# Score masks of two banks as four quarter-array products, and one wait for two maxima

## The chip, the core and the metric

The kernel runs on one core of a Trainium2 chip. The metric is the device time of one execution in microseconds, the median of several runs. [...]

## The reference

A pre-LN block over 32 sequences of 512 tokens, 256 wide: attention with 16 heads of 16, in which a query sees itself and the 63 keys before it, then an RWKV channel mix.

```
x = x + attn(layernorm(x))     # q, k = rmsnorm(proj(x)); v = proj(x)
    scores = q @ k.T * scale;  allowed = (key <= query) & (query - key < 64)
    out = softmax(where(allowed, scores, -inf)) @ v  ->  @ wo.T + wo_b
x = x + ffn(layernorm(x))      # xr, xk mix each token with the one before
    out = sigmoid(xr @ W_r.T) * (square(relu(xk @ W_k.T)) @ W_v.T)
```

## The kernel before

One call of `body` works on several sequences at once: it transposes the input of sequence s+2 (`lead`), projects q, k and v of s+1 (`front`), does attention of s (`attend`) and the channel mix of s-1 (`ffn`). `schedule` writes three bodies and one with all four parts, then a loop over 14 pairs of full bodies, then the last three. The order on every engine is written out by hand.

Scores are computed twice. Scores A (`scores_a`, stage n = 0 to 15) serve only to find each query's maximum: bank n holds, for 128 queries of token tile t = n // 4, four heads by 128 keys. PSUM bank n % 4 of `bank_a` = (`bank_s0`, `bank_s1`, `bank_o0`, `bank_o1`) takes it, so a bank comes round every fourth n. The mask comes first, as a product of `ident_b` with `mask_a`: two matmuls of 512 columns, each on 64 output rows (L980; `mask_a[0]` for the first tile, `mask_a[1]` for the others). Eight score matmuls add to it (L988), for four heads and two windows of 64 queries. VectorE reduces the bank to four maxima (`maximum`, L700), which counts up `max_ready`. From n = 4 on TensorE waits for `max_ready` at each bank's mask, up to maximum n - 4.

Scores B (`scores_b`, mask L1004, scores L1010) come later, transposed, with the negative maximum as rows of the operands, and go through ScalarE's exp to the product with v.

Between the banks of scores A stand other steps of TensorE: a q/k projection (`project_qk`, L911 and six L938) after n = 4 and n = 10, a v projection (`project_v`, six L952) after n = 7 and n = 13, a last q/k projection after the loop, and after n = 3 the transposes of LN2's output (`transposes(xn2, k, ...)`, L915, four for each k; they read `xn2`, which lies in `kact`). The transposed maxima (L1107) follow the last projection. VectorE does, beside the 16 maxima, a sum of squares (L688) and the clip of a projection's result (`clip`, L679) after maximum 4 and after maximum 10.

Of the kernel before, what the change touches and what calls it, by code (L numbers as in the profile page):

```python
# [16 lines left out]
WINDOW = 64  # L17
P = 128
TILES = L // P
KT = D // P  # L20
# [36 lines left out]
def past(count):  # L57

    return not isinstance(count, int) or count > 0
# [9 lines left out]
def build(nc, x, wqkT, wvT, woP, wrT, wkT, wfT, bqk, bo, bv, qn, kn, mu, out):  # L69
    ctx = ExitStack()  # L70
    with ctx:
        def sb(name, shape, dt=FP32):
            return ctx.enter_context(nc.sbuf_tensor(name, shape, dt))
# [4 lines left out]
        def sem(name):  # L78
            return ctx.enter_context(nc.semaphore(name))
# [24 lines left out]
        ident_b = sb("ident_b", [P, P], BF16)  # L104
        mask_a = [sb(f"mask_a{i}", [P, 4, P], BF16) for i in range(2)]
# [39 lines left out]
        xn2 = kact[:, :, :].rearrange("p k (a d) -> p (k a) d", d=D)  # L145
# [16 lines left out]
        bank_a = bank_s + bank_o  # L162


        def sems(*names):
            return [sem(n) for n in names]
# [4 lines left out]
        stack_loaded = [[sem(f"stack_loaded{i}{j}") for j in range(2)] for i in range(2)]  # L171
# [7 lines left out]
        qk_clipped, sumsq_ready, qkn_ready, rest_ready, max_ready, neg_rest_ready, neg2_ready = sems(  # L179
            "qk_clipped", "sumsq_ready", "qkn_ready", "rest_ready", "max_ready", "neg_rest_ready",  # L180
            "neg2_ready")
# [11 lines left out]
        bo_done, x2T_done, k_done, r_done, kv_done = sems("bo_done", "x2T_done", "k_done", "r_done", "kv_done")  # L193

        CONSTS = 12
        BANKS = TILES * HEADS // 4

        STACK_LOADS = 16 * 2 * len(Q_SLOTS)
# [705 lines left out]
        def _(pe):  # L904
# [8 lines left out]
            def transposes(xn, k, done):  # L913
                for t in range(TILES):
                    last = nc.tensor.transpose(bank_t[k][:, P * t:P * t + P], xn[:, t, P * k:P * k + P],  # L915
                                               ident[:, :])
                last.then_inc(done, 1)
# [7 lines left out]
            def project_qk(s, f, t):  # L925

                if past(count := f.after(TILES, t)):
                    pe.wait_ge(qk_clipped, count)
                if t == 0:
                    if past(count := s.after(TILES, 0)):  # L930
                        pe.wait_ge(x1_ready, count)
                    if past(count := s.after(TILES, -TILES - 2)):
                        pe.wait_ge(kvr_ready, count)
                    pe.wait_ge(xT_lo_ready, f.after(KT, KT))
                add_bias(bank_p[0][:, :], 0, 2 * D)
                for k in range(KT):
                    for x_half, w_half in ((xT_hi, w_qk_hi), (xT_hi, w_qk_lo), (xT_lo, w_qk_hi)):
                        last = nc.tensor.matmul(  # L938
                            bank_p[0][:, :], x_half[:, k, P * t:P * t + P], w_half[:, k, :], start=False,
                            stop=(k == KT - 1 and x_half is xT_lo))  # L940
                last.then_inc(qk_done, 1)
# [13 lines left out]
                            stop=(k == KT - 1 and x_half is xT_lo))  # L955
                last.then_inc(v_done, 1)

            def scores_a(s, n):

                q, k = q_st[s.parity], k_st[s.parity]  # L960
                t, c = n // 4, n % 4
                dst = bank_a[n % 4]


                if n < 2:
                    if past(count := s.after(BANKS, 0)):
                        pe.wait_ge(prob_ready, count)
                elif n == 2:
                    if past(count := s.after(TILES, 0)):
                        pe.wait_ge(x1_ready, count)  # L970
                elif n == 3:
                    if past(count := s.after(TILES, 0)):
                        pe.wait_ge(o_turned, count)
                    if past(count := s.after(TILES, -TILES - 1)):
                        pe.wait_ge(kvr_ready, count)
                else:
                    pe.wait_ge(max_ready, s.after(BANKS, n - 3))
                for half in range(2):
                    rows = slice(WINDOW * half, WINDOW * half + WINDOW)
                    nc.tensor.matmul(dst[rows, :], ident_b[:, rows],  # L980
                                     mask_a[min(t, 1)][:, :, :].rearrange("p h k -> p (h k)"),
                                     start=True, stop=False, skip_group_check=True)
                for j in range(4):
                    for half in range(2):
                        h, i = 4 * c + j, 2 * t + half
                        lo = max(0, WINDOW * (i - 1))
                        hi = WINDOW * (i + 1)
                        last = nc.tensor.matmul(  # L988
                            dst[WINDOW * half:WINDOW * half + WINDOW, P * (j + 1) - (hi - lo):P * (j + 1)],
                            q[0:STACK, h, WINDOW * i:hi], k[0:STACK, h, lo:hi],  # L990
                            start=False, stop=True, skip_group_check=True)
                last.then_inc(a_done, 1)
# [81 lines left out]
            def body(s, lead, front, attend, ffn):  # L1074
# [4 lines left out]
                for n in range(BANKS):  # L1079

                    if attend:
                        if n % (BANKS // 2) == 0:
                            pe.wait_ge(stack_loaded[s.parity][2 * n // BANKS], s.after_half(STACK_LOADS, STACK_LOADS))
                        scores_a(s, n)
                    if ffn and n == 3:
                        pe.wait_ge(xn2_ready, g.after(TILES, TILES))

                        if front:
                            pe.wait_ge(xT_lo_ready, f.after(KT, KT))
                        else:  # L1090
                            pe.wait_ge(relu_ready, g.after(KT, 0))
                            if attend:
                                pe.wait_ge(part0_ready, s.after(TILES, TILES))
                                pe.wait_ge(rest_ready, s.after(TILES, TILES))
                        for k in range(KT):
                            transposes(xn2, k, x2T_done)
                    if front and n in QK_AT:
                        project_qk(s, f, QK_AT.index(n) + 1)
                    if front and n in V_AT:
                        project_v(s, f, V_AT.index(n) + 1)  # L1100
# [28 lines left out]
                for n in range(BANKS):  # L1129
# [12 lines left out]
                    if attend and n % 4 == 3 and n > 4:  # L1142

                        t = n // 4 - 1
# [37 lines left out]
            token_product(bank_p[0][:, 0:D], lambda k: kact[:, k, 0:P], w_o, False, bo_done)  # L1182
            pe.wait_ge(bo_ready, 1)
            schedule(pe, body)


# [37 lines left out]
```

## Time and profile before

| | us |
|---|---|
| median of 3 runs | 1733.19 (1731.89 to 1735.48) |
| the profiled execution | 1731.6 |
| its span, first to last instruction | 1729.8 |
| TensorE busy (matmul) | 1640.7 (95%) |
| VectorE busy | 1276.8 (74%) |
| ScalarE busy | 1074.4 (62%) |
| GpSimd busy | 931.1 (54%) |

The mean granted clock of TensorE is 0.984. [...] A row of the timeline may merge several instructions that follow each other; its second number then reaches from the first start to the last end.

### The profile page before, as it was taken

The page shows a single profiled execution, that of the slowest core. Times are in us where ns is not written, and L with a number is a line of the kernel's source. Part 1 is how long each engine was busy: PE and PEld are TensorE (multiplying, and loading weights), DVE is VectorE, ACT ScalarE, POOL GpSimd, SP SyncE. Part 2 cuts the span into 40 slices and gives each one's busy share as a digit, 9 for nine tenths or more (in the row PEclk, how much of TensorE's full clock was granted, in tenths as well). Part 3 has the DMA queues.
Part 4 walks back from the last instruction along what each step waited for, and adds up shares of the span by engine and source line. Part 5 has one row for each costly group of instructions (what it writes and reads, how often), then busy time and mean ns, then how long its engine had stood idle before and what let it go on. Part 6 is the DMA issues. An engine that isn't in the chain of part 4 may idle for free.

```text
span 1729.8 us, 59588 instructions
## 1 busy us (share of the span) xinstructions
PE 1640.7 (95%) x22661; PEld 1228.0 (71%) x22661; DVE 1276.8 (74%) x2970; ACT 1074.4 (62%) x2081; POOL 931.1 (54%) x892
## 2 busy tenths in 40 slices
PE   1589999999999999999999999999999999999985
PEld 1457777777777777777777777777777777777764
DVE  3677877777877777787777778877777787777752
ACT  0456666667666666766666676666667666666642
POOL 5235556556555655555655555565556556555433
PEclk9799999999999999999999999999999999999997
DMA  2332244333334433323443323344332334433220
GB/s 67 82 82 70 81 110 112 100 92 88 83 90 112 112 100 88 93 77 94 112 112 97 94 82 83 97 112 112 88 98 82 84 101 111 113 88 94 74 60 25
DMA packets 265086, 157.93 MB, mean 91 GB/s; under 512 B 16034, under 2 KB 264611, under 8 KB 264868
## 3 DMA queue, kind: packets, MB, share of 16 engines
q1 hardware_dynamic: 264868, 154.47, 33.2%
q8 instruction: 204, 3.34, 0.8%
q14 instruction: 14, 0.11, 0.0%
HBM read 35.40 MB, written 16.78 MB: 30 GB/s over the span
## 4 chain that ended last, share of the span: by engine, by line
PE 93%; POOL 3%; DVE 2%; issue 1%; DMA 1%; ACT 1%; SPq 0%; POOLq 0%; DVEq 0%; ACTq 0%
PE bank_p L922 13%; PE bank_o L1030 10%; PE bank_p L938 10%; PE bank_s L1004 9%; PE bank_s L1010 7%; PE bank_o L922 7%; PE bank_p L952 6%; PE bank_t L1053 5%; PE bank_s L980 4%; PE bank_o L988 4%; PE bank_t L915 4%; PE bank_t L1046 4%; PE bank_o L980 3%; PE bank_s L988 3%; PE bank_p L911 2%
## 5 line engine op out<-in xcount | busy, mean ns | idle before, releaser
L593 ACT ACTIVATE prob<-bank_s 128x512 f32<-128x512 f32 x512 | 305.1, 596 | 124.1 <-PE bank_s L1010 120.7
L1010 PEld LDWEIGHTS bank_s<-q_st,k_st 99*128 99x128 bf16 (+1 forms) x4096 | 188.5, 100 | 80.2 <-issue 27.3
L387 POOL TENSOR_TENSOR parts<-rest,parts 128x512 bf16<-128x512 f32 x128 | 150.6, 1177 | 108.6 <-ACT parts L531 108.6
L1010 PE MATMUL bank_s<-q_st,k_st 99*128 99x64 bf16 (+1 forms) x4096 | 207.3, 194 | 0.0
L1004 PE MATMUL bank_s<-mask_b,ident_b 128*128 128x512 bf16 x512 | 199.6, 390 | 4.9 <-DMA q_st<-neg_p 4.8
L466 ACT ACTIVATE v_own<-bank_p 128x256 f32<-128x256 f32 x128 | 48.4, 378 | 224.4 <-PE bank_p L952 224.4
L700 DVE TENSOR_REDUCE smax<-bank_s 128x4 f32<-128x512 f32 x256 | 166.5, 682 | 15.0 <-PE bank_s L988 15.0
L700 DVE TENSOR_REDUCE smax<-bank_o 128x4 f32<-128x512 f32 x256 | 166.3, 681 | 13.6 <-PE bank_o L988 13.6
L425 POOL TENSOR_SCALAR rstd<-mv 128x4 f32<-128x4 f32 x32 | 7.3, 230 | 312.1 <-DVE mv L666 312.1
L377 POOL TENSOR_SCALAR x_in<-x_in,mv,rstd 128x256 f32<-128x256 f32 x128 | 156.0, 1226 | 0.2 <-POOL rstd L427 0.2
L393 POOL TENSOR_TENSOR xT_lo<-x2T,xT_hi 128x512 fp32r<-128x512 f32 x64 | 75.4, 1180 | 134.9 <-ACT xT_hi L613 134.9
L477 ACT ACTIVATE sq<-qk 128x512 f32<-128x512 f32 x128 | 138.9, 1085 | 1.4 <-DVE qk L679 1.4
L714 DVE STREAM_TRANSPOSE o_tok<-bank_o 128x512 f32<-128x512 f32 x128 | 90.3, 705 | 61.7 <-PE bank_o L1030 61.7
L400 POOL TENSOR_TENSOR x<-x,gate 128x256 f32<-128x256 f32 x128 | 89.6, 731 | 69.5 <-DVE kact L670 57.5
L938 PE MATMUL bank_p<-w_qk_hi,xT_hi 128*128 128x512 f32 x256 | 126.8, 495 | 0.0
L679 DVE TENSOR_SCALAR qk<-bank_p 128x512 f32<-128x512 f32 x128 | 88.2, 689 | 51.3 <-PE bank_p L938 48.1
L757 DVE SCALAR_TENSOR_TENSOR rest<-bank_t,qk_scale,parts 128x256 f32<-128x256 f32 x128 | 60.6, 474 | 71.8 <-ACT parts L527 71.0
L738 DVE TENSOR_TENSOR x<-x,bank_p 128x256 f32<-128x256 f32 x96 | 40.0, 417 | 95.8 <-PE bank_p L922 95.8
L988 PEld LDWEIGHTS bank_o<-k_st,q_st 96*64 96x64 bf16 x2048 | 95.3, 110 | 21.4
L980 PE MATMUL bank_o<-mask_a,ident_b 128*64 128x512 bf16 x512 | 108.1, 389 | 0.0
L988 PE MATMUL bank_o<-k_st,q_st 96*64 96x128 bf16 (+1 forms) x2048 | 107.8, 215 | 0.0
L1030 PE MATMUL bank_o<-prob,v_mix 128*17 128x64 f32 x4096 | 107.4, 223 | 0.0
(137 smaller groups left out, 4537.6 us busy)
## 6 DMA issues: line engine op xcount, KB each, us to landing
q_st<-parts SPq DMA_DIRECT2D x384, 128.0 KB, 2.6
k_st<-parts SPq DMA_DIRECT2D x384, 128.0 KB, 2.6
x_in<-x SPq DMA_DIRECT2D x32, 512.0 KB, 4.0
x<-x SPq DMA_DIRECT2D x32, 512.0 KB, 3.9
out<-x SPq DMA_DIRECT2D x32, 512.0 KB, 2.9
q_st<-neg_p SPq DMA_DIRECT2D x96, 16.0 KB, 2.1
x2T<-wqkT SPq DMA_DIRECT2D x1, 512.0 KB
xr<-wvT SPq DMA_DIRECT2D x1, 256.0 KB
```

The lines of the kernel that those rows point to most:

```text
L377: nc.gpsimd.tensor_scalar(x_in[:, t, :], x_in[:, t, :], mv1[:, t, 0:1], rstd1[:, t:t + 1], ALU.subtract, ALU.mult).then_inc(xn1_ready, 1)
L387: nc.gpsimd.tensor_tensor(parts[:, 2, :, P * t:P * t + P], rest[t % 2][:, :, :], parts[:, 1, :, P * t:P * t + P], ALU.subtract).then_inc(p ...
L477: nc.scalar.activation(sq[t % 2][:, :].rearrange("p (g h r) -> p g r h", r=HD, h=GROUP), qk[:, t, :].rearrange("p (g r h) -> p g r h", r=H ...
L593: nc.scalar.activation(prob[n % 3][:, :, :].rearrange("p h q -> p (h q)"), bank_s[n % 2][:, :], ACT.Exp).then_inc(prob_ready, 1)
L700: nc.vector.tensor_reduce(smax[:, t, 4 * c:4 * c + 4], bank_a[n % 4][:, :].rearrange("p (h k) -> p h k", h=4), AX.X, ALU.max).then_inc(max ...
L922: last = nc.tensor.matmul(dst, lhs(k), w[:, k, :], start=(first and k == 0), stop=(k == KT - 1))
L938: last = nc.tensor.matmul(bank_p[0][:, :], x_half[:, k, P * t:P * t + P], w_half[:, k, :], start=False, stop=(k == KT - 1 and x_half is xT ...
L980: nc.tensor.matmul(dst[rows, :], ident_b[:, rows], mask_a[min(t, 1)][:, :, :].rearrange("p h k -> p (h k)"), start=True, stop=False, skip_ ...
L988: last = nc.tensor.matmul(dst[WINDOW * half:WINDOW * half + WINDOW, P * (j + 1) - (hi - lo):P * (j + 1)], q[0:STACK, h, WINDOW * i:hi], k[ ...
L1004: nc.tensor.matmul(dst[:, :], ident_b[:, :], mask_b[min(i, 1)][:, :, :].rearrange("p h q -> p (h q)"), start=True, stop=False, skip_group_ ...
L1010: last = nc.tensor.matmul(dst[P - (hi - lo):P, WINDOW * j:WINDOW * j + WINDOW], k[0:ROWS, h, lo:hi], q[0:ROWS, h, WINDOW * i:hi], start=Fa ...
L1030: last = nc.tensor.matmul(cells[:, quad // 2, quad % 2, 2 * (i % 2):2 * (i % 2) + 2, :], v[:, t, h, :], prob[n % 3][:, j, :], start=True, ...
```

## The change

For the first token tile (n = 0 to 3) the mask comes as before. From n = 4 on, the masks of banks n and n+1 come in together at every even n, by the new `masks_a`: four matmuls of 64 rows by 64 output rows, each with a tile position of its own. The rows 0 to 63 of `ident_b` and `mask_a[1]` feed bank n, the rows 64 to 127 bank n+1. (The two halves of `mask_a[1]` are alike, by its construction.)

The waits for `max_ready` at the masks go. In their place stands, at odd n from 5 to 13, a wait ahead of the last two of the bank's eight score matmuls, for the maxima up to n - 2; for the first pair the wait stands between the two groups of LN2's transposes, or in n = 3 where a body has no channel mix. The wait for the loaded stack moves from ahead of the mask to behind it.

```
+            def masks_a(n):
+                for half in range(2):
+                    for bank in range(2):
+                        src, rows = slice(WINDOW * bank, WINDOW * bank + WINDOW), slice(WINDOW * half, WINDOW * half + WINDOW)
+                        nc.tensor.matmul(bank_a[(n + bank) % 4][rows, :], ident_b[src, src],
+                                         mask_a[1][src, :, :].rearrange("p h k -> p (h k)"),
+                                         start=True, stop=False, skip_group_check=True,
+                                         tile_position=(WINDOW * bank, WINDOW * half))
...
-                else:
-                    pe.wait_ge(max_ready, s.after(BANKS, n - 3))
-                for half in range(2):
...
+                if t == 0:
+                    for half in range(2):
...
+                elif n % 2 == 0:
+                    masks_a(n)
+                if n % (BANKS // 2) == 0:
+                    pe.wait_ge(stack_loaded[s.parity][2 * n // BANKS], s.after_half(STACK_LOADS, STACK_LOADS))
                 for j in range(4):
+                    if j == 3 and n % 2 and (3 if not ffn else 5) <= n < BANKS - 1:
+                        pe.wait_ge(max_ready, s.after(BANKS, n - 1))
...
-                        if n % (BANKS // 2) == 0:
-                            pe.wait_ge(stack_loaded[s.parity][2 * n // BANKS], s.after_half(STACK_LOADS, STACK_LOADS))
-                        scores_a(s, n)
+                        scores_a(s, n, ffn)
...
-                        for k in range(KT):
-                            transposes(xn2, k, x2T_done)
+                        transposes(xn2, 0, x2T_done)
+                        if attend:
+                            pe.wait_ge(max_ready, s.after(BANKS, 2))
+                        transposes(xn2, 1, x2T_done)
```

TensorE around LN2's transposes in a body with all four parts, before. `bank_t` takes the transposes, `bank_s0` is the bank of n = 4:

```order
L915 MATMUL bank_t0<-ident,kact 128x128 [waits xT_lo_ready,xn2_ready]
L915 MATMUL bank_t0<-ident,kact 128x128 x3
L915 MATMUL bank_t1<-ident,kact 128x128 x4
L977 REGISTER_ALU
L980 MATMUL bank_s0<-mask_a1,ident_b 64x512 [waits max_ready]
L980 MATMUL bank_s0<-mask_a1,ident_b 64x512
L988 MATMUL bank_s0<-k_st0,q_st0 64x128 x8
```

and the same place after the change (in it the masks of pairs are L963, those of the first tile L989, the scores L1004):

```order
L915 MATMUL bank_t0<-ident,kact 128x128 [waits xT_lo_ready,xn2_ready]
L915 MATMUL bank_t0<-ident,kact 128x128 x3
L1111 REGISTER_ALU
L915 MATMUL bank_t1<-ident,kact 128x128 [waits max_ready]
L915 MATMUL bank_t1<-ident,kact 128x128 x3
L963 MATMUL bank_s0<-mask_a1,ident_b 64x512
L963 MATMUL bank_s1<-mask_a1,ident_b 64x512
L963 MATMUL bank_s0<-mask_a1,ident_b 64x512
L963 MATMUL bank_s1<-mask_a1,ident_b 64x512
L1004 MATMUL bank_s0<-k_st0,q_st0 64x128 x8
```

The wait for maxima moved from the mask of n = 4 into the transposes, and the mask of n = 5 (`bank_s1`) came forward to n = 4.

TensorE from n = 6 to the v projection, before:

```order
L980 MATMUL bank_o0<-mask_a1,ident_b 64x512 [waits max_ready]
L980 MATMUL bank_o0<-mask_a1,ident_b 64x512
L988 MATMUL bank_o0<-k_st0,q_st0 64x128 x8
L977 REGISTER_ALU
L980 MATMUL bank_o1<-mask_a1,ident_b 64x512 [waits max_ready]
L980 MATMUL bank_o1<-mask_a1,ident_b 64x512
L988 MATMUL bank_o1<-k_st0,q_st0 64x128 x8
L952 MATMUL bank_p1<-w_v_hi,xT_hi 128x256 [waits v_ready]
```

and after the change:

```order
L963 MATMUL bank_o0<-mask_a1,ident_b 64x512
L963 MATMUL bank_o1<-mask_a1,ident_b 64x512
L963 MATMUL bank_o0<-mask_a1,ident_b 64x512
L963 MATMUL bank_o1<-mask_a1,ident_b 64x512
L1004 MATMUL bank_o0<-k_st0,q_st0 64x128 x8
L1004 MATMUL bank_o1<-k_st0,q_st0 64x128 x6
L999 REGISTER_ALU
L1004 MATMUL bank_o1<-k_st0,q_st0 64x128 [waits max_ready]
L1004 MATMUL bank_o1<-k_st0,q_st0 64x128
L952 MATMUL bank_p1<-w_v_hi,xT_hi 128x256 [waits v_ready]
```

The wait that stood at the masks of n = 8 and n = 9, behind the v projection, now stands ahead of it, in the scores of n = 7.

## Rows read from the trace of the kernel before

**Rows 1.** The page, part 4: the chain that ended last, shares of the span

```profile
PE 93%; POOL 3%; DVE 2%; issue 1%; DMA 1%; ACT 1%; SPq 0%; POOLq 0%; DVEq 0%; ACTq 0%
```

**Rows 2.** Busy time by stretch: us, each engine's busy time, granted clock, DMA

```profile
840.80:891.60 50.80, 50.67 (x710) 37.94 (x708) 39.22 (x93) 33.42 (x65) 28.64 (x27) 1.00 0.35 93
```

**Rows 3.** Waits: who for whom, us in total, times, longest

```profile
PEld bank_s L980 <- DVE smax L700: 0.4, 1, 0.4
```

**Rows 4.** Timeline of TensorE in one body: start, us, what

```profile
845.45 1.09 PE L915 MATMUL bank_t<-ident,kact 128*128 128x128 f32 x8
846.47 0.41 PE L980 MATMUL bank_s<-mask_a,ident_b 128*64 128x512 bf16 x2
...
848.19 0.39 PE L938 MATMUL bank_p<-w_qk_lo,xT_hi 128*128 128x512 f32 x1
848.41 0.40 PE L938 MATMUL bank_p<-w_qk_hi,xT_lo 128*128 128x512 f32 x1
848.74 0.41 PE L980 MATMUL bank_s<-mask_a,ident_b 128*64 128x512 bf16 x2
...
849.65 0.38 PE L980 MATMUL bank_o<-mask_a,ident_b 128*64 128x512 bf16 x2
849.87 0.39 PE L988 MATMUL bank_o<-k_st,q_st 96*64 96x128 bf16 x8
850.19 0.39 PE L952 MATMUL bank_p<-w_v_hi,xT_hi 128*128 128x256 f32 x1
850.42 0.28 PE L952 MATMUL bank_p<-w_v_lo,xT_hi 128*128 128x256 f32 x1
...
850.89 0.28 PE L952 MATMUL bank_p<-w_v_hi,xT_lo 128*128 128x256 f32 x1
851.10 0.41 PE L980 MATMUL bank_s<-mask_a,ident_b 128*64 128x512 bf16 x2
...
852.23 0.39 PE L988 MATMUL bank_o<-k_st,q_st 96*64 96x128 bf16 x8
...
853.92 0.40 PE L938 MATMUL bank_p<-w_qk_hi,xT_lo 128*128 128x512 f32 x1
...
858.99 0.40 PE L938 MATMUL bank_p<-w_qk_hi,xT_lo 128*128 128x512 f32 x1
```

**Rows 5.** Timeline of VectorE in the same body

```profile
844.88 1.28 DVE L700 TENSOR_REDUCE smax<-bank_s 128x4 f32<-128x512 f32 x2
846.08 1.28 DVE L700 TENSOR_REDUCE smax<-bank_o 128x4 f32<-128x512 f32 x2
...
848.85 0.69 DVE L679 TENSOR_SCALAR qk<-bank_p 128x512 f32<-128x512 f32 x1 [0.31 <-PE bank_p L938]
849.46 0.68 DVE L700 TENSOR_REDUCE smax<-bank_s 128x4 f32<-128x512 f32 x1
```

**Rows 6.** Timeline of TensorE in scores B, first and later blocks

```profile
814.98 0.38 PE L1004 MATMUL bank_s<-mask_b,ident_b 128*128 128x512 bf16 x1
815.29 0.44 PE L1010 MATMUL bank_s<-q_st,k_st 99*64 99x64 bf16 x8
...
819.14 0.39 PE L1004 MATMUL bank_s<-mask_b,ident_b 128*128 128x512 bf16 x1
819.37 0.40 PE L1010 MATMUL bank_s<-q_st,k_st 99*128 99x64 bf16 x8
```

**Rows 7.** Timelines of VectorE and TensorE in the last sequence's scores A

```profile
1656.43 1.27 DVE L700 TENSOR_REDUCE smax<-bank_s 128x4 f32<-128x512 f32 x2
...
1657.76 0.41 PE L980 MATMUL bank_s<-mask_a,ident_b 128*64 128x512 bf16 x2
```

**Rows 8.** Timelines of ScalarE and GpSimd in the body of rows 4

```profile
846.27 1.09 ACT L547 ACTIVATE x2T<-bank_t 128x512 f32<-128x512 f32 x2 [0.39 <-PE bank_t L915]
...
847.78 2.04 POOL L355 TENSOR_TENSOR rest<-x2T 128x512 f32<-128x512 f32 x2
...
859.95 0.59 ACT L564 ACTIVATE neg_p<-bank_s 16x512 bf16<-16x512 f32 x1 [1.06 <-PE bank_s L1107]
```

More of the change, by code:

```diff
@@ L956, in project_v, with scores_a @@
                 last.then_inc(v_done, 1)
-            def scores_a(s, n):
+            def masks_a(n):
[6 more added lines that the diff above has]
+                                         tile_position=(WINDOW * bank, WINDOW * half))
+            def scores_a(s, n, ffn):
                 q, k = q_st[s.parity], k_st[s.parity]
@@ L975, in scores_a @@
                         pe.wait_ge(kvr_ready, count)
-                else:
-                    pe.wait_ge(max_ready, s.after(BANKS, n - 3))
-                for half in range(2):
[L979 to L982, printed above, removed]
+                if t == 0:
+                    for half in range(2):
+                        rows = slice(WINDOW * half, WINDOW * half + WINDOW)
+                        nc.tensor.matmul(dst[rows, :], ident_b[:, rows],
+                                         mask_a[0][:, :, :].rearrange("p h k -> p (h k)"),
+                                         start=True, stop=False, skip_group_check=True)
+                elif n % 2 == 0:
+                    masks_a(n)
+                if n % (BANKS // 2) == 0:
+                    pe.wait_ge(stack_loaded[s.parity][2 * n // BANKS], s.after_half(STACK_LOADS, STACK_LOADS))
                 for j in range(4):
+                    if j == 3 and n % 2 and (3 if not ffn else 5) <= n < BANKS - 1:
+                        pe.wait_ge(max_ready, s.after(BANKS, n - 1))
                     for half in range(2):
```

## The prediction

> **What bounds the kernel now.** I read the page's first part and its chain of waits, then the waits, then one body of the loop on TensorE and VectorE side by side. TensorE makes up 93% of the chain that ended last [rows 1]. A body of the loop takes 50.80 us, and in such a stretch TensorE is busy for 50.67 us at a granted clock of 1.00 [rows 2]. So every nanosecond between two starts on TensorE counts, and each of the 32 sequences pays it. The reader is to see two more things. First, TensorE hardly ever waits for the maxima now: the score masks did so once in the whole run, for 0.4 us [rows 3]. Second, VectorE is close behind it. In the stage of scores A it works through maxima, sums of squares and clips one after the other and idles only a few tenths of a us at a time [rows 5]. A wait for a maximum that is moved forward in TensorE's order can therefore become real.
>
> I call T0 the start of the last matmul of the projection at n=4, 848.41, and T1 that of the one at n=10, 853.92; that of the projection after the loop is 858.99 [rows 4]. From T0 to T1 are 5.51 us, from T1 to the third 5.07 us.
>
> **What the change removes.** The two half-width mask matmuls of a bank start together and hold TensorE for 0.22 us, 849.65 to 849.87 [rows 4]. A pair of banks now pays 0.44 us. The four quarter-array matmuls sit in four different corners of the array and, if all four stream at once, take the time of one, 0.22 us. That takes 0.22 us off each of the six pairs of a sequence, 1.32 us.
>
> **What it adds on TensorE: changes of tile form.** No row of this trace has a matmul on 64 of the array's rows, so the price of going between quarter tiles and the half-width tiles of the scores is not shown. The nearest rows are changes between full and half width. The half-width masks after a projection start 0.33 us after the last projection matmul, where projection matmuls follow each other in 0.22 us (848.19, 848.41, 848.74) [rows 4]: 0.11 us extra. The first scores B of a sequence, on 64 output columns, start 0.31 us after their mask, where the full-width ones of later blocks start after 0.23 us [rows 6]: 0.08 us extra. I take 0.10 us for each change. The bounds are nothing (if four quarters and two halves can follow each other as masks and scores of one width do now) and 0.15 us (half of the 0.30 us that the V projection at n=7 costs by entering and leaving: 1.45 us from the masks of n=7 to those of n=8, less 0.44 for bank 7 and 0.70 for six matmuls at 0.117, the pitch from 850.42 to 850.89) [rows 4]. Where the masks of a pair follow full-width work (pairs 4/5, 8/9 and 14/15) a change stood there already, and only the one on leaving is new. Pairs 6/7, 10/11 and 12/13 stand between scores and get two. That is 3 + 6 = 9 new changes, 0.9 us.
>
> [...]
>
> **What it adds on TensorE: earlier waits.** How long a release takes is seen in the last sequence, where VectorE sets the pace: the second maximum of 1656.43 + 1.27 ends at 1657.70, and the masks that waited for it start at 1657.76 [rows 7], 0.06 us.
>
> At n=5 the wait before the last two score matmuls asks for four maxima. They were ready at 846.08 + 1.28 = 847.36 [rows 5], and n=5 comes after 848.7. It costs nothing. The waits at n=9 and n=11 ask for maxima 0 to 7 and 0 to 9; TensorE has a V projection or a q/k projection ahead of them, and the maxima are over before that. Nothing either.
>
> At n=7 the wait asks for six maxima, so for maximum 5. VectorE does sum of squares 0 and clip 1 ahead of it. Clip 1 can't start before the projection at n=4 is done: 848.85, then maximum 5 from 849.46 to 850.14 [rows 5]. TensorE is released at 850.20, that is T0 + 1.79. It gets there, without the masks of n=5 and with one block for 6/7, at T0 + 0.33 + 0.22 + 0.22 + 0.22 + 0.17 + two changes of 0.10 = T0 + 1.36. It stands for 0.43 us (0.63 if changes are free). So nothing that is saved or paid between T0 and this wait matters. Behind the waiting matmul stand the V projection and banks 8 to 10. Counting on from T0 + 1.79: the rest of bank 7 and the change to V 0.15 (0.32 from 849.87 to 850.19 for eight matmuls, less six at 0.028) and V with its change back 0.91 (850.19 to 851.10) give 2.85; the mask block 0.22 and a change 0.10; scores 8 and 9 0.44; change, block, change 0.42, which is 4.03; from the start of scores 10 to T1 1.69 (852.23 to 853.92). T1 is T0 + 5.72, against 5.51 before: **0.21 us longer** (0.09 shorter with free changes).
>
> From T1 on the same happens at n=13, which asks for maximum 11, behind clip 2: 1.79 + 0.15 + 0.91 + 0.22 + 0.10, then scores 14 at 0.22 and 1.69 from scores 15 on give 5.08, against 5.07: **0.01 us longer** (0.09 shorter with free changes).
>
> In LN2's transposes the second four now wait for two maxima. Before, the eight ran from 845.45 to 846.47 [rows 4], so the second four started near 845.96. The two maxima end at 844.88 + 1.28 = 846.16 [rows 5], and with 0.06 TensorE goes on at 846.22: 0.26 us. Until T0 there is one mask block as before, and one new change: **0.36 us longer** (0.26 with free changes). ScalarE waits for the second transposes, and GpSimd for its copies; but the copies end at 846.27 + 1.09 = 847.36, and GpSimd, at work on the output until then, takes the first at 847.78 and the second about 1 us later [rows 8]. That hides the 0.26 us.
>
> After the third projection nothing gets later by more than TensorE itself. Clip 3 comes up to 0.2 us later against it, since V 2 does and ScalarE's squares follow; but ScalarE and VectorE next wait for the transposed maxima anyway (ScalarE for 1.06 us) [rows 8], and these keep their place. The wait for the stack behind the masks of n=0 and n=8 has never held TensorE [rows 3] and costs nothing. No DMA, no step on GpSimd or SyncE moves.
>
> **Sum.** 0.21 + 0.01 + 0.36 = 0.58 us for a sequence. Sequences 0 to 30 have projections beside the scores (the first has its wait at n=3 instead of in LN2, priced alike); the last is paced by the maxima and doesn't change. 31 x 0.58 = 18.0 us. The profiled execution took 1731.6 us, so 1749.6 us; the median of the runs was 1.6 us higher, which gives **1751.2 us**. With changes at 0.06 us each the sum is 0.38 us, at 0.15 us 0.83 us (five of the nine changes lie on the path): 1745 to 1759 us.
>
> **The rivals.**
> Free changes. Masks and scores of one width follow each other with no gap now, and quarter tiles might too. Against it: both width changes in the trace cost something. -0.09 - 0.09 + 0.26 = 0.08 us, 31 x 0.08 = 2.5 us: 1735.7 us. The waits then eat nearly all of the 1.32 us.
>
> Faster: quarters enter free. If the weights of a quarter tile may be loaded beside whatever streams, then pairs 4/5, 8/9 and 14/15 also lose the 0.10 us that the half-width masks pay on entry today, and no other change costs anything: 0.08 - 0.30 = -0.22 us, 1733.2 - 6.8 = 1726.4 us. It decides once the nine changes and the three entries come to less than -0.08 us on the path. For it speaks only that no row excludes it.
>
> The four quarters don't stream together, only the two of one bank. Then the change doesn't do what it says: a block takes 0.44 us. At 6/7 and 12/13 the standing time at the wait takes that up (0.43 us against 0.22), at the other four pairs it doesn't: 0.58 + 0.88 = 1.46 us, 45 us, 1778.5 us. In the trace the two halves of one bank do run together, and the quarters write two different banks, which speaks against it.
>
> **Chances.** Forecast (changes cost 0.06 to 0.15 us) 0.60; free changes 0.15; faster 0.13; no concurrency 0.12. A run of this kernel can tell 0.2% from no change, 3.5 us. Faster 0.13, within 0.2% (free changes) 0.15, slower 0.72. The range from 1731 to 1762 us holds the forecast with its bounds and the free changes, and leaves out most of the two others.
>
> **What would show it.** In the changed profile: four L963 masks within some 0.03 us, and scores 0.32 us after them (0.22 if free); two long stands of TensorE in a body, at n=7 and n=13, with maximum 5 and 11 ending 0.06 us before the next score matmul; a stand of 0.26 us in L915's transposes; T0 to T1 of 5.72 us; a body of about 51.4 us. The forecast is wrong if T0 to T1 comes to 5.4 us (changes free), or if the masks of a pair take 0.44 us, or if maximum 5 comes earlier than clip 1 allows.

## The result, and the profile after

| | before | after |
|---|---|---|
| median of the runs, us | 1732.74 (1731.89 to 1735.48, 4 runs) | 1785.52 (1777.79 to 1789.57, 4 runs) |
| ratio after / before | | 1.0296 [1.0259, 1.0334] |
| the profiled execution, us | 1731.6 | 1786.64 |
| its span, us | 1729.8 | 1784.8 |

The kernel became slower, as forecast, but by 53 us and not by 18. The time lies outside the range, which ended at 1762.

In all rows PE is TensorE, PEld its weight loads, DVE is VectorE, ACT ScalarE, POOL GpSimd and SP SyncE; a q behind a name is that engine's sequencer.

The page of the kernel after, the head and the chain that ended last (it answers to [rows 1]):

```profile
span 1784.8 us, 59325 instructions
PE 75%; DVE 10%; issue 8%; POOL 3%; ACT 2%; DMA 1%; DVEq 0%; SPq 0%; ACTq 0%; POOLq 0%
```

TensorE fell from 93 to 75% of the chain. VectorE rose from 2 to 10%; the maxima (L700, `smax`) that TensorE now waits for are 4% of the span in that chain.

"Issue" rose from 1 to 8%. It is time in which the engine waited for nothing that the profile shows, and most of it is not the subject of this document: the holes counted below come to 21 us, 1.2% of the span.

TensorE in one body after (start, us, what; it answers to [rows 4]):

```profile
812.64 0.39 PE L911 MATMUL bank_p<-bias_p,ones_rows 65*128 65x512 bf16 x1 [2.01 <-DVE gate L766]
...
818.28 0.41 PE L963 MATMUL bank_s<-mask_a,ident_b 64*64 64x512 bf16 x4
818.62 0.41 PE L1004 MATMUL bank_s<-k_st,q_st 96*64 96x128 bf16 x8
...
820.35 0.40 PE L938 MATMUL bank_p<-w_qk_hi,xT_lo 128*128 128x512 f32 x1
820.68 0.41 PE L1004 MATMUL bank_s<-k_st,q_st 96*64 96x128 bf16 x8
821.02 0.41 PE L963 MATMUL bank_o<-mask_a,ident_b 64*64 64x512 bf16 x4
821.36 0.58 PE L1004 MATMUL bank_o<-k_st,q_st 96*64 96x128 bf16 x14
822.13 0.25 PE L1004 MATMUL bank_o<-k_st,q_st 96*64 96x128 bf16 x2 [0.18 <-DVE smax L700]
822.31 0.39 PE L952 MATMUL bank_p<-w_v_hi,xT_hi 128*128 128x256 f32 x1
...
823.21 0.41 PE L963 MATMUL bank_s<-mask_a,ident_b 64*64 64x512 bf16 x4
823.55 0.64 PE L1004 MATMUL bank_s<-k_st,q_st 96*64 96x128 bf16 x16
824.12 0.41 PE L963 MATMUL bank_o<-mask_a,ident_b 64*64 64x512 bf16 x4
824.46 0.41 PE L1004 MATMUL bank_o<-k_st,q_st 96*64 96x128 bf16 x8
...
826.20 0.39 PE L938 MATMUL bank_p<-w_qk_hi,xT_lo 128*128 128x512 f32 x1
...
831.34 0.40 PE L938 MATMUL bank_p<-w_qk_hi,xT_lo 128*128 128x512 f32 x1
```

Matmuls that follow each other overlap in such rows: those at 848.19 and 848.41 in [rows 4] take 0.39 and 0.40 us and start 0.22 us apart. So the cost of a matmul is read here from the distance between two starts.

Four points are to be seen here.
- The four quarters of a block stream together: a block and its change take 0.34 us to the next scores (818.28 to 818.62), for two banks.
- A change of tile form costs 0.12 us each way. Masks to scores takes 0.34 us where the masks of one bank take 0.22 [rows 4], and eight scores take 0.34 us up to the next masks (820.68 to 821.02), where they took 0.22.
- The stand at n=7 is there. TensorE goes on at 822.13, which is T0 + 1.78; the forecast had T0 + 1.79. T0 to T1 is 5.85 us (forecast 5.72, before 5.51), T1 to the third 5.14 us (5.08, before 5.07).
- The first row of the body stands behind a hole of 2.01 us. No body in the loop has that before, and the forecast knows nothing of it.

VectorE in this stretch (it answers to [rows 5]):

```profile
820.79 0.69 DVE L679 TENSOR_SCALAR qk<-bank_p 128x512 f32<-128x512 f32 x1 [0.43 <-PE bank_p L938]
821.39 0.68 DVE L700 TENSOR_REDUCE smax<-bank_s 128x4 f32<-128x512 f32 x1
```

Maximum 5 ends at 821.39 + 0.68 = 822.07 and TensorE is released 0.06 us later.

The LN2 wait is best seen in the next body, TensorE:

```profile
868.48 1.40 PE L915 MATMUL bank_t<-ident,kact 128*128 128x128 f32 x8
869.81 0.41 PE L963 MATMUL bank_s<-mask_a,ident_b 64*64 64x512 bf16 x4
```

and VectorE:

```profile
867.88 1.28 DVE L700 TENSOR_REDUCE smax<-bank_s 128x4 f32<-128x512 f32 x2
```

The eight transposes reach over 1.40 us instead of 1.09, 0.31 us more (forecast 0.26). The maxima end at 869.16.

The waits after (who for whom, us in total, times, longest; it answers to [rows 3]):

```profile
PE bank_p L911 <- issue: 15.6, 7, 2.8
PE bank_o L1004 <- DVE smax L700: 6.1, 32, 0.3
PE bank_p L911 <- DVE gate L766: 6.0, 3, 2.1
PE bank_s L1004 <- DVE smax L700: 5.7, 31, 0.2
```

L911 is the first matmul of a body. The trace of before has a single wait for "issue" there, of 0.6 us, ahead of the loop. After there are nine holes more, of 1.9 to 2.8 us, 21 us in all: six are labelled "issue", and three are put down to VectorE's gate and have the same place and size. All nine stand at the head of the loop, which holds two bodies, at 9 of the 13 passes that follow a jump back. Behind six of the nine the granted clock drops as well, to 0.50. One of them, TensorE's timeline:

```profile
284.87 1.03 PE L922 MATMUL bank_p<-w_f,kact 128*128 128x256 f32 x4
...
288.43 0.39 PE L911 MATMUL bank_p<-bias_p,ones_rows 65*128 65x512 bf16 x1 [2.54 <-issue]
```

and busy time by stretch from there (us, each engine's busy time, granted clock, DMA; the columns of [rows 2]):

```profile
288.40:290.00 1.60, 1.57 (x7) 1.33 (x8) 0.00 (x0) 0.00 (x0) 0.00 (x0) 0.95 0.56 147
290.00:293.20 3.20, 3.20 (x28) 2.60 (x28) 2.43 (x6) 1.34 (x4) 0.67 (x1) 0.50 0.30 101
293.20:296.00 2.80, 2.80 (x44) 2.15 (x41) 2.13 (x4) 1.62 (x3) 2.20 (x5) 0.99 0.00 0
```

TensorE stood still for 2.54 us, and some 1.6 us after it started again the granted clock is at 0.50 for 3.2 us. Behind the other five the low stretch is about as long, but it begins between 0 and 1.5 us after the start (at 1341.48 the first 1.5 us are at 0.50 already). Such a body takes 7.53 to 7.72 us from its start to the projection at n=4 and not 6.32, so each costs 1.2 to 1.4 us on top. The length of the stand does not decide it: behind the one of 2.65 us at 707.58 the granted clock stays at 1.00, and so it does behind those at 812.64 (2.01 us) and 1448.34 (2.29 us), while the one of 1.87 us at 497.57 is followed by a drop.

The account: a body without a stand takes 51.42 to 51.55 us (812.64 to the next L911 at 864.19 is the longest), 51.49 in the mean, against 50.63 measured the same way before, 0.86 more, and 31 x 0.86 = 27 us. The stands make 21 us, the clock behind them 6 x 1.3 = 8 us. That is 56 us, against 55 between the spans.

The measure of the first part, used in all experiments below, is the distance between the L911 matmuls of a body: from its start to the projection at n=4, from there to n=10, and on to the third. Before it is 5.87, 5.52 and 5.06 us, after 6.32, 5.84 and 5.15: +0.45, +0.32 and +0.09.

### The profile page after: what moved, and what is told of

Same layout as the page of the kernel before. It is cut to its first block, busy times and chain, and to the rows that moved or that the text cites. A ratio compares the mean times of both kernels' runs of the same rounds, so it can differ in the third digit from the quotient of the medians.

```text
span 1784.8 us, 59325 instructions
## 1 busy us (share of the span) xinstructions
PE 1618.5 (91%) x22405; PEld 1216.5 (68%) x22661; DVE 1280.8 (72%) x2970; ACT 1076.3 (60%) x2081; POOL 929.9 (52%) x892
## 3 DMA queue, kind: packets, MB, share of 16 engines
q8 instruction: 204, 3.34, 0.8%
## 4 chain that ended last, share of the span: by engine, by line
PE 75%; DVE 10%; issue 8%; POOL 3%; ACT 2%; DMA 1%; DVEq 0%; SPq 0%; ACTq 0%; POOLq 0%
PE bank_p L922 11%; PE bank_p L938 10%; PE bank_o L1046 9%; PE bank_s L1026 8%; PE bank_o L922 6%; PE bank_t L1069 5%; PE bank_p L952 5%; PE bank_s L1020 4%; DVE smax L700 4%; PE bank_t L1062 3%; PE bank_t L915 3%; PE bank_p L911 2%; PE bank_o L1004 2%; PE bank_s L1004 2%; PE bank_o L963 1%
## 5 line engine op out<-in xcount | busy, mean ns | idle before, releaser
L700 DVE TENSOR_REDUCE smax<-bank_s 128x4 f32<-128x512 f32 x256 | 167.3, 684 | 33.8 <-PE bank_s L1004 33.7
L700 DVE TENSOR_REDUCE smax<-bank_o 128x4 f32<-128x512 f32 x256 | 166.6, 683 | 22.7 <-PE bank_o L1004 22.7
L363 POOL TENSOR_TENSOR xr<-xr,x2T 128x512 f32<-128x512 f32 x64 | 75.7, 1182 | 75.8 <-ACT xr L498 75.8
L1004 PE MATMUL bank_o<-k_st,q_st 96*64 96x128 bf16 (+1 forms) x2048 | 106.3, 220 | 6.3 <-DVE smax L700 6.1
L1004 PEld LDWEIGHTS bank_o<-k_st,q_st 96*64 96x64 bf16 x2048 | 78.6, 109 | 46.2 <-issue 32.9
L1004 PEld LDWEIGHTS bank_s<-k_st,q_st 96*64 96x64 bf16 x2048 | 74.3, 110 | 49.1 <-issue 34.7
L1004 PE MATMUL bank_s<-k_st,q_st 96*64 96x128 bf16 (+1 forms) x2048 | 101.6, 221 | 6.4 <-DVE smax L700 5.7
```

Of the source, the lines that this page charges most:

```text
L700: nc.vector.tensor_reduce(smax[:, t, 4 * c:4 * c + 4], bank_a[n % 4][:, :].rearrange("p (h k) -> p h k", h=4), AX.X, ALU.max).then_inc(max ...
L1004: last = nc.tensor.matmul(dst[WINDOW * half:WINDOW * half + WINDOW, P * (j + 1) - (hi - lo):P * (j + 1)], q[0:STACK, h, WINDOW * i:hi], k[ ...
```

## The experiments

Two questions were open: what the 0.86 us are made of, and what the stands are. The theory at the start was that of the forecast for the first, and for the second that the loop head had moved to a bad place in TensorE's instruction stream. The rivals were the waits and the length of a pass. A place is counted in blocks of 256 instructions, which is what comes with one packet of the DMA queue "instruction": the page of before has 204 such packets in 3.34 MB, 16 KB each, and in its trace 21 of them start from 79.3 to 272.8 us, ahead of the first jump back, while TensorE issues 5254 matmuls and weight loads and 126 instructions for registers, semaphores and the like, 256 to a packet. That the packets are TensorE's is read from this number. "Stands" counts the heads of loop passes, of 13, with a hole of over 1.5 us in the profiled execution. Ratios are against runs of the kernel before that were taken beside it.

### First group: place against waits

**e1**, the change with three TensorE instructions more ahead of the loop, so that its head has the place of before:

```
+            for _ in range(1):
+                nc.tensor.matmul(bank_p[1][:, 0:WINDOW], ones_rows[:, :], ones_rows[:, 0:WINDOW], start=True, stop=True)
...
+            pe.wait_ge(bo_ready, pe.to_reg(1))
             schedule(pe, body)
```

> The changed kernel with three more instructions on TensorE ahead of its first work (one 64-column matmul with its weight load, one register load), so that the loop's first instruction stands at the same place of TensorE's instruction stream as in the kernel before (three places further than in the changed kernel). Nothing in the loop changes. In the changed kernel's profile TensorE stands 1.9 to 2.8 us at the head of 9 of the 13 repeated loop passes, and runs 1.25 us longer behind 7 of these stands. Theory (the stands come from where the loop lies in the instruction stream): none of them is left, quiet bodies stay at 51.5 us, 31 x 0.86 = 27 us over the kernel before, about 1759 us. Rival (the moved waits or the quarter tiles bring them): they stay, about 1785 us.

Measured 1772.67 us, 1.0229 [1.0190, 1.0267], the three distances as after, 6 stands. Neither expectation: place alone does not remove them, though it changes their number.

**e2**, the kernel before with its loop head put where that of after is, by 126 such matmuls and one register load, which are 253 instructions (with the three of e1 they are 256, one packet):

```
+            for _ in range(126):
+                nc.tensor.matmul(bank_p[1][:, 0:WINDOW], ones_rows[:, :], ones_rows[:, 0:WINDOW], start=True, stop=True)
...
+            pe.wait_ge(bo_ready, pe.to_reg(1))
```

> The kernel before with 253 more instructions on TensorE ahead of its first work (126 small matmuls with their weight loads while TensorE still waits for its weights, one register load). 253 is 256 less 3: if instructions are fetched in blocks of 256, the loop's first instruction then has the same place in a block as in the changed kernel, and none of the changed kernel's masks or waits is there. Theory (place): stands of about 2 us at the head of most repeated loop passes, 15 to 30 us more than the kernel before, 1748 to 1763 us. Rival (waits or tiles): no stands, 1733 to 1735 us.

Measured 1734.36 us, 1.0007 [0.9989, 1.0024], 2 stands (1.53 and 1.93 us). The place of after brings the kernel before a trace of the trouble and not the whole. The theory of place alone falls.

**e3**, the change with late waits: in LN2's transposes ahead of the last one, and at n=7 and n=13 ahead of the last V matmuls instead of the last scores (and e1's three instructions):

```
+                    if maxima is not None and t == TILES - 1:
+                        pe.wait_ge(max_ready, maxima)
...
+                        if maxima is not None and k == KT - 1 and x_half is xT_lo:
+                            pe.wait_ge(max_ready, maxima)
...
-                    if j == 3 and n % 2 and (3 if not ffn else 5) <= n < BANKS - 1:
+                    if j == 3 and n % 2 and (3 if not ffn else 5) <= n < BANKS - 1 and not (front and n in V_AT):
```

> The changed kernel with its three early waits moved later, to instructions that TensorE reaches after the maxima are done: the first pair's wait to the last of LN2's eight transposes, those of n=7 and n=13 to the last matmul of the v projection behind them; loop placed as in the kernel before (as in the first run). All quarter-array masks stay. Theory (the early waits cost 0.31 us in LN2 and leave nothing of the masks' saving before n=7 and n=13): a body loses 1.32 us of masks and pays nine changes of tile form at the 0.12 us that the changed kernel shows, 1.03 us, so it takes 0.2 to 0.3 us less than before: 1724 to 1728 us. Rival (the change of tile form costs more than the concurrency gives wherever it stands): 1733 us or above.

Measured 1731.33 us (1723.79 to 1741.6, 10 runs), 0.9992 [0.9967, 1.0017]. TensorE in a body of e3:

```profile
842.76 0.39 PE L913 MATMUL bank_p<-bias_p,ones_rows 65*128 65x512 bf16 x1
...
844.82 0.41 PE L969 MATMUL bank_o<-mask_a,ident_b 64*64 64x512 bf16 x4
845.16 0.64 PE L1010 MATMUL bank_o<-k_st,q_st 96*64 96x128 bf16 x16
...
846.63 0.41 PE L969 MATMUL bank_s<-mask_a,ident_b 64*64 64x512 bf16 x4
...
848.23 0.39 PE L913 MATMUL bank_p<-bias_p,ones_rows 65*128 65x512 bf16 x1
...
853.01 0.39 PE L913 MATMUL bank_p<-bias_p,ones_rows 65*128 65x512 bf16 x1
```

The distances are 6.00, 5.47 and 4.78 us: with the waits out of the way, +0.13, -0.06 and -0.28 against before. These give the price of a change of tile form without any wait. The first has one change, 0.13. The second saves three blocks, 0.66, and pays five changes: (0.66 - 0.06) / 5 = 0.12. The third saves three and pays three: (0.66 - 0.28) / 3 = 0.127. The masks as such gain 0.21 us a body, so the loss of the change is that of its waits. The profiled execution (the fastest, 1723.79) has no stand.

**e4**, the waits of the change with the masks of before, one bank at a time (and e1's three instructions):

```
-                if t == 0:
+                if True:
...
-                elif n % 2 == 0:
-                    masks_a(n)
```

> The changed kernel's waits with the masks of the kernel before (two half-width matmuls ahead of each bank's scores, no pairs); loop placed as in the kernel before. Theory: 0.31 us in LN2's transposes; at n=7 and n=13 TensorE arrives 0.16 us ahead of the maximum and stands for it; 0.6 us a body, 31 x 0.6 = 19 us, about 1752 us. Rival (the waits are hidden and the quarter tiles cost the time): 1733 to 1736 us.

Measured 1762.21 us, 1.0158 [1.0122, 1.0194], distances 6.20, 5.70 and 5.24: +0.33, +0.18 and +0.18, 0.69 us a body where 0.6 was expected; 7 stands, and an eighth hole of 1.49 us. So the stands need no quarter tile. The waits alone bring them.

### Second group: what a stand is, and which wait costs what

**e5**, the kernel before with `hint_back_edge` left out on TensorE. The trace of before has on TensorE one `BRANCH_PREFETCH_HINT` in each of the 14 passes, that of e5 has none:

```
+                    hint_back_edge=eng is not nc.tensor
```

> The kernel before, with the prefetch hint for the loop's closing branch left out on TensorE alone (the other engines keep theirs). It has none of the change. It measures what a loop pass costs whose first instructions aren't there when TensorE branches back to them. Theory (the stands at loop heads in the changed kernel are this fetch, in passes where the hinted block isn't there in time): a stand of 1.5 to 2.8 us at the head of all 13 repeated passes, and a slower clock behind some, 26 to 45 us over the kernel before, 1759 to 1778 us. Rival (the stands are something else, a semaphore or a DMA): no stands, 1733 us, or stands of another length.

Measured 1791.97 us, 1.0317 [1.0290, 1.0344]. Its wait for "issue" at L911, and one such row of TensorE's timeline:

```profile
PE bank_p L911 <- issue: 41.6, 14, 4.2
...
602.51 0.60 PE L911 MATMUL bank_p<-bias_p,ones_rows 65*128 65x512 bf16 x1 [3.59 <-issue]
```

The same signature as after: same line, the label that most of them have after, a granted clock of 0.50 at 12 of the 13, for 3.4 to 6.8 us. All 13 heads have a stand here. Masks and waits are those of before. A stand is thus what a jump back without the hint looks like. The trace of after agrees on one more point: in the 4.4 us from 284.0 up to the L911 at 288.43, behind the stand, its DMA view has one instruction packet (queue, packets, MB, share of the engines):

```profile
q8 instruction: 1, 0.02, 1.9%
```

When that packet comes says more than that it comes. Between 276.0 and 284.9 the same view has none; the one packet starts at 285.0, 0.9 us before the stand begins. Ahead of all nine stands the last instruction packet starts 2.9 to 3.5 us before the first matmul of the pass, and none starts in the 9 us before it. Ahead of the four heads without a stand one packet starts some 5.2 us before the first matmul and a second 0.0 to 0.9 us before it. So in the passes with a stand the packet starts when the pass before is almost over, 0.6 to 1.1 us before the stand begins. In e5 the last packet ahead of each of the 13 stands starts 0.2 to 1.3 us before the stand begins. In the trace of before four of the 13 heads have their last packet 3.6 to 5.3 us ahead and no stand: a little earlier is in time. The profile does not name the instructions that a packet holds; that this one holds the loop's head is read from the times.

**e6**, the change with the loop head of TensorE aligned to the start of a block of 256 instructions:

```
+                    head_slot={eng.engine: 0} if eng is nc.tensor else {}
```

> The changed kernel with TensorE's loop aligned so that its first instruction is the first of a 16 KB fetch block. The first two runs showed that a shift by three neither removes the stands (6 of 13 left) nor brings them all into the kernel before (2 of 13). Theory (they come from timing in the pass, the early waits above all, and place has a small part): stands at 4 to 9 of 13 heads, 1770 to 1785 us. Rival (a head in the middle of a block is the cause): none, about 1760 us.

Measured 1761.9 us (1759.67 to 1762.61), 1.0143 [1.0117, 1.0170], no stand. That is the number of the rival in the expectation, which held a head in the middle of a block to be the cause; e10 below speaks against that cause. The page of e6 has 191 instruction packets where that of after has 204. What is left, 27 us over before, is about the 27 us of the first part. In place of the stands a small wait turned up in 10 of the 13 passes, in scores B. Its waits, and one of them on TensorE's timeline:

```profile
PE bank_s L1021 <- DMA q_st<-neg_p: 7.4, 11, 4.4
...
312.43 0.39 PE L1021 MATMUL bank_s<-mask_b,ident_b 128*128 128x512 bf16 x1 [0.35 <-DMA q_st<-neg_p]
```

(4.4 us of it is one wait that is no part of this.)

**e7**, only the LN2 wait late, those at n=7 and n=13 as in the change; **e8**, only those late, the LN2 wait as in the change. Both are halves of e3's diff, with e1's three instructions.

> The changed kernel with the first pair's wait moved from the fifth to the last of LN2's eight transposes; the waits at n=7 and n=13 stay early; loop placed as in the kernel before. Theory of the parts: the early LN2 wait costs 0.31 us a body, so a quiet body takes 51.5 - 0.31 = 51.2 us, 31 x 0.55 = 17 us over the kernel before without stands: 1750 us. How many stands stay (6 with both early waits, none in the profile with none) tells which wait brings them: each adds 2 to 3.3 us, so 1750 to 1765 us.

> The changed kernel with the waits of n=7 and n=13 moved to the last matmul of the v projection behind them; the wait between LN2's transposes stays early; loop placed as in the kernel before. Theory of the parts: T0 to T1 5.46 and T1 to the third projection 4.78 us as with all waits late, LN2 part 6.32 us as in the changed kernel, a quiet body 50.7 to 50.8 us, 3 to 4 us over the kernel before without stands: 1736 us, and up to 1750 us if the LN2 wait alone brings the stands.

e7: 1765.57 us, 1.0167 [1.0141, 1.0194], distances 6.00, 5.83 and 5.15, 6 stands. e8: 1741.43 us (1734.1 to 1753.51, 10 runs), 1.0045 [1.0019, 1.0070], distances 6.32, 5.46 and 4.78, 4 stands. The effects add up: the LN2 wait costs 0.32 us (6.32 less 6.00), the wait at n=7 0.37 us (5.83 less 5.46), that at n=13 0.37 us (5.15 less 4.78). None of the three acts on another's segment.

### Third group: the place again, with fewer stands to blur it

e9 and e10 are e3, less e1's three instructions, with the loop head aligned at 0 and at 64, e11 is the kernel before at 0, e12 the change at 230, which leaves 26 instructions of a block from the head on. The diff is e6's with the number changed.

> The kernel of the third run (all quarter-array masks, the three waits late), with TensorE's loop aligned to the start of a fetch block as in the sixth. The third run's profile showed bodies of 50.42 us without stands at loop heads, but its runs spread from 1723.8 to 1741.6 us. Theory (the spread is stands in some executions, and alignment ends them): no stand, a spread of a few us, 31 x 0.21 = 6.5 us under the kernel before for the masks, and up to 14 x 0.5 us given back where the alignment made the sixth run wait 0.5 us for the rows of maxima in each loop pass: 1725 to 1733 us. Rival (the spread has another cause): it stays.

> As the run before it, with the loop's first instruction at the 65th place of a fetch block instead of the first. Theory (a head that has most of a block behind it needs no further fetch in time): no stands at this place either, and if the 0.5 us before scores B go with the exact place, 1725 to 1727 us. Rival (only the block's very start is safe): some stands, 1730 to 1745 us.

> The kernel before, its loop on TensorE aligned to the start of a fetch block. Both theories: no stands, as in its profile now. If alignment alone gives time (its runs have ranged from 1729.4 to 1741.1), it shows here and is not to be credited to the masks: 1730 to 1734 us; with 0.5 us before scores B in each pass up to 1740 us.

> The changed kernel with its loop's first instruction at the 231st place of a fetch block, so that 26 instructions are left in the block. Theory (the hinted block is fetched in time, but what counts is how much of the loop's start it holds): stands at most or all heads, 9 to 13, 1785 to 1795 us. Rival (place doesn't matter apart from the block's start): 6 to 9 stands as in the changed kernel, 1772 to 1787 us.

| | us (runs) | ratio | stands |
|---|---|---|---|
| e9 | 1732.29, 1730.1 to 1733.65 (11) | 0.9985 [0.9974, 0.9996] | 0 |
| e10 | 1732.51, 1729.13 to 1733.58 (11) | 0.9982 [0.9967, 0.9998] | 0 |
| e11 | 1738.32, 1736.57 to 1739.3 (9) | 1.0026 [1.0016, 1.0036] | 0 |
| e12 | 1766.74, 1766.65 to 1766.83 (2) | 1.0189 [1.0170, 1.0207] | 0 |

With the head aligned, e3's spread of 18 us shrinks to 3.5 in e9, and the late waits come out under the kernel before, by 0.15 to 0.18%. In e9 the wait for the `neg_p` DMA, seen in e6, takes back some 0.5 us a pass; e11 pays for the same in the kernel before. e9 and e11 have their heads at the same place, and between them lie 6.0 us (1738.32 less 1732.29, 0.35%), which is the 31 x 0.21 = 6.5 us that the masks gain by e3's distances. e12 was to show stands at every head if little in the block behind the head were the cause. It has none, so that theory fell.

### Fourth group: the length of a pass, the distance moved, one wait alone

**e13**, the kernel before with VectorE slowed ahead of clips 1 and 2, so that TensorE waits for maxima while its own instructions stay what they were:

```
+                        for i in range(3 if t in (1, 2) else 0):
+                            nc.vector.tensor_scalar(spare[t - 1][:, i, :], bank_p[0][:, 0:416], -CLIP, CLIP, ALU.max, ALU.min)
```

> The kernel before, with three extra clips of 416 columns into a spare buffer ahead of clip 1 and of clip 2 on VectorE (their results aren't used). TensorE's instructions are those of the kernel before, one for one, and stand at the same places; its passes get longer, since the masks of n=10 and n=14 wait for late maxima: 0.5 to 0.9 us a body, 1749 to 1762 us by itself. Theory (timing decides whether the head of the loop is there in time, whatever makes the pass longer): stands at 3 to 9 of 13 heads, 8 to 25 us more. Rival (the moved waits themselves or the tile forms bring them): no stand.

Measured 1769.8 us (1769.36 to 1770.69), 1.0205 [1.0177, 1.0234], distances 5.87, 5.82 and 5.67, and no stand. The wait in the profile, the matmul behind one of them, and a loop head without a hole:

```profile
PE bank_o L983 <- DVE smax L703: 13.5, 31, 0.4
...
808.49 0.39 PE L914 MATMUL bank_p<-bias_p,ones_rows 65*128 65x512 bf16 x1
...
825.29 0.41 PE L983 MATMUL bank_o<-mask_a,ident_b 128*64 128x512 bf16 x2 [0.44 <-DVE smax L703]
```

A body takes 51.75 us here, more than after, and TensorE stands for maxima, for 0.91 us a body where 0.5 to 0.9 was expected. A longer pass and standing for VectorE, as e13 has them, do not bring the stands.

**e14**, the change with 64 of e1's matmuls, which moves the loop head by 128 instructions without any alignment:

> The changed kernel with 128 more instructions on TensorE ahead of its first work (64 small matmuls with their weight loads), so that the loop lies half a fetch block further, without the alignment instruction that the runs at places 0, 64 and 230 had. Theory (the place in a block decides together with timing, the natural place is a bad one): few or no stands, 1759 to 1766 us. Rival (it was the alignment instruction that ended the stands, not the place): 6 to 9 stands, 1772 to 1787 us.

Measured 1765.64 us (2 runs), 1.0181 [1.0145, 1.0217], no stand, and some 0.8 us a pass at the `neg_p` DMA. So it is the place that removes the stands in e6 and e12, and not something that the alignment adds.

**e15**, the kernel before with the LN2 wait alone:

```
-                        for k in range(KT):
-                            transposes(xn2, k, x2T_done)
+                        transposes(xn2, 0, x2T_done)
+                        if attend:
+                            pe.wait_ge(max_ready, s.after(BANKS, 2))
+                        transposes(xn2, 1, x2T_done)
```

> The kernel before with one part of the change alone: the wait for two maxima between the two groups of LN2's transposes (the waits at the masks stay and are then met already for the first pair). Body 0.31 to 0.33 us longer, 31 x 0.32 = 10 us, 1743 to 1745 us without stands. If the early LN2 wait brings stands by itself, 3 to 6 of them, 1750 to 1760 us; if the waits ahead of the v projection are needed, none.

Measured 1740.27 us (1738.79 to 1741.71, 10 runs), 1.0032 [1.0018, 1.0046], distances 6.20, 5.52 and 5.06, no stand. The wait costs 0.33 us by itself, as in e4 and e7. 31 x 0.33 would be 10 us. The spans of the two profiled executions are 8.4 us apart (1738.2 and 1729.8), the medians 5.5 (1740.27 and 1734.57, the runs of before beside it, which reach from 1730.07 to 1739.46). Most of the 10 us is thus there between two quiet executions; what the runs of before have more in their median was not traced.

## Why the prediction was right and wrong

**That TensorE bounds, and that the waits eat the gain: right.** The masks gain 0.21 us a body when nothing waits (e3), the waits of LN2, n=7 and n=13 cost 0.32, 0.37 and 0.37 us (e7, e8), and -0.21 + 1.06 = 0.85 is the 0.86 us measured.

**Four quarters stream as one: right.** A block and a change take 0.34 us, less than the 0.44 that a block alone would take without concurrency. That rival is excluded, and so are the two with free changes.

**A change of tile form: right in kind, mis-sized.** The term was 0.10 us with bounds of 0 and 0.15; it measured 0.12 to 0.127. It lies five times on the path, 0.10 to 0.13 us a body.

**The stand at n=7: right.** Forecast T0 + 1.79, measured T0 + 1.78, with maximum 5 behind clip 1 and 0.06 us to the release. From there to T1 the sum fell short by 0.14 us (4.07 against 3.93): 0.02 at bank 7's end, 0.07 in the changes around pairs 8/9 and 10/11, and 0.05 in the stretch from scores 10 to T1, taken unchanged from before (1.69, measured 1.74). At n=13 it fell short by 0.06 (5.14 against 5.08).

**The LN2 wait: right in place, mis-sized.** 0.26 forecast, 0.31 to 0.33 measured (the transposes' row, e15, e4). The term took only the time up to the release. Some 0.05 us beyond it are left, and no run isolates them.

**The sum for a body:** 0.58 forecast, 0.86 measured. The three mis-sized terms, all to the same side, are worth 9 us over 31 sequences. By them alone the time would have been near 1759 to 1762 us, which is what the kernel takes when the stands are removed (e6), at the range's end.

**The step that failed** is "After the third projection nothing gets later by more than TensorE itself". It looked at which engine waits for which, and not at the jump back, between the end of one pass and L911 of the next. There TensorE lost 21 us in nine stands, and 8 us more to the clock. The argument also took a body as the unit and multiplied by 31; a cost at every second body's border could not appear in it. The one 0.6 us wait for "issue" at L911 in the trace of before was the only trace of such a thing, and it was not used.

**What is settled of the stands, and what is open.** They go with a late instruction packet at the jump back: in the trace of after the last one starts 2.9 to 3.5 us before the first matmul of each of the nine passes, 0.6 to 1.1 us before the stand begins. Without the hint (e5) all 13 heads have a stand, and the last packet starts 0.2 to 1.3 us before it. They need neither quarter tiles (e4) nor a longer pass (e13). They are gone when the loop head stands elsewhere (e6, e12, e14), in every run at another place (0, 64, 230, and 128 instructions on). At the first place or a few instructions from it (a wait that is moved or added ahead of the loop shifts the head by some, too, and this was not evened out in each run) they come with the moved waits (after 9, e1 6, e4 7, e7 6, e8 4), hardly without them (e2 2, before, e13 and e15 0), and e3's profiled execution had none, though its spread of 18 us against e9's 3.5 suggests that other executions had some. Why the packet starts late with moved waits at that place stays open; no run isolates it.

## What to carry to other kernels

Put a price on where a wait moves in the queue before pricing what the move saves: here 0.21 us of gain stood against 1.06 us of waits, and the same masks with the waits placed a few matmuls later gave a kernel 0.15 to 0.18% under the one before (e9, e10), and 0.35% under it where both have their loop head at the same place (e9, e11). Look at the head of every long loop as a place of its own: compare the first instruction of each pass between two versions, and where holes appear there, move the head before judging the edit, in both versions alike. A hole of 2 us on TensorE costs more than itself if the granted clock falls behind it: here 1.2 to 1.4 us more, at six of nine.

## What the hardware showed that was not expected

- Stands of 1.9 to 2.8 us at a jump back that keeps its hint (after), and 2.2 to 4.2 us at all 13 without it (e5, 57 us over the kernel before).
- After six of the nine stands (1.9 to 2.8 us) the granted clock is 0.50 for some 3 us, beginning 0 to 1.6 us after TensorE started again: 1.2 to 1.4 us each. After the other three (2.0 to 2.7 us) it stays at 1.00.
- Of two loops with the same instructions, the one with its head moved is steadier (3.5 against 18 us of spread, e9 and e3). All six runs with a moved head, aligned or not (e6, e9, e10, e11, e12, e14), wait 11 to 15 times for the `neg_p` DMA in scores B, mostly 0.2 to 1.1 us each time, where all the others wait 1 to 3 times in all. The link between the two wasn't tested.
